# Running the first chunk's attention ahead of the others, with filler multiplications in its waits

## The edit

- The four orders of layer 1 are replaced. Chunk 0's attention mostly goes ahead of chunk 1's, and chunk 0's shared block is its first, not its fifth.
- Before the named stages of chunk 0, TensorE is given multiplications of ones by ones into bank 0, which nothing reads.
- Banks 4 to 7 serve the attention of every chunk, with `wo`, `turn3` and `logit` of chunk 0 on banks 2 and 3.
- `zav` gives sums and values transposed and spread over all 128 rows. `aturn` and its copy fall away, and the reciprocal covers 128x512 elements a chunk, not 128x64.
- Some signals become finer (each tile of a norm, each group of `exp`, each half of `div`, each fetch of chunk 0).
- In the routing, four shifted additions become one scan, and the pieces become eight, not nine.

```diff
-SHARED = 4
+SHARED = (0, 4, 4, 4)
 ORDER1 "DVE":
-        "combine:0 combine:1 max:0 combine:2 max:1 combine:3 div:0 add:0 div:1 route0:0 add:1 route1:0 max:2 "
...
+        "combine:0 combine:1 max:0 combine:2 div:0 combine:3 add:0 max:1 route0:0 route1:0 route2:0 route3:0 "
+        "route4:0 route5:0 hm:0 div:1 prod:1 route6:0 route7:0 add:1 prod:2 hm:1 prod:3 hm:2 hm:3 prod:4 hm:4 "
...
 ORDER1 "PE":
-        "turn2:0 q:0 score:0 turn2:1 q:1 mturn:0 score:1 scoreT:0 mturn:1 zav:0 scoreT:1 aturn:0 turn2:2 wo:0 "
-        "zav:1 q:2 turn3:0 aturn:1 logit:0 wo:1 score:2 g:0 u:0 g:1 turn3:1 mturn:2 logit:1 u:1 scoreT:2 g:2 u:2 "
-        "zav:2 g:3 gturn:0 e:0 aturn:2 u:3 e:1 turn2:3 wo:2 e:2 y:0 e:3 g:4 y:1 u:4 y:2 g:5 e:5 u:5 y:3 g:6 "
...
+        "turn2:0 q:0 score:0 mturn:0 scoreT:0 zav:0 wo:0 turn2:1 q:1 score:1 turn3:0 mturn:1 logit:0 scoreT:1 "
+        "g:0 u:0 zav:1 g:1 u:1 g:2 y:0 turn2:2 wo:1 q:2 gturn:0 u:2 g:3 e:1 u:3 g:4 e:2 u:4 e:3 y:1 turn3:1 e:4 "
...
+FILL = {"q": 4, "score": 2, "mturn": 8, "scoreT": 2, "zav": 2, "wo": 13, "turn3": 14, "logit": 2}
...
                     for g in range(HG):
-                        last = nc.scalar.activation(eT[:, g, :], bank[FIRST_BANK[n] + g][:, :], ACT.Exp, bias=keyoff[:, n:n + 1])
-                    last.then_inc(s.exp1_ready, 1)
+                        nc.scalar.activation(eT[:, g, :], bank[4 + g][:, :], ACT.Exp, bias=keyoff[:, n:n + 1]).then_inc(s.exp1_ready, 1)
...
             def divide(c):
...
+                half = [slice(h * CH // 2, (h + 1) * CH // 2) for h in range(2)]
+                v.wait_ge(s.av_mm, 2 * c + 1)
+                for h in range(2):
+                    last = nc.vector.reciprocal(rz1[:, half[h]], bank[4][:, half[h]])
+                step(last)
+                v.wait_ge(s.av_mm, 2 * c + 2)
...
+                    nc.vector.tensor_tensor(aT1[:, half[h]], bank[5][:, half[h]], rz1[:, half[h]], ALU.mult).then_inc(s.at1_ready, 1)
...
-                    running(rb, rc, 1)
+                    step(nc.vector.tensor_tensor_scan(rd[:, t, :].rearrange("p t e -> p (t e)"), reset,
+                                                      rb[:, t, :].rearrange("p t e -> p (t e)"), 0.0, ALU.mult, ALU.add))
                 elif piece == 5:
-                    running(rc, rd, 2)
-                    running(rd, rc, 4)
-                    running(rc, rd, 8)
...
                 elif stage == "zav":
...
-                            at = (j % 2 * HG + g) * VW
-                            last = mm(bank[FIRST_BANK[n] + j // 2][:, at:at + VW], cut(eT[:, g, :], j), Vd[:, n * HG + g, :])
...
+                    for g in range(HG):
+                        pe.wait_ge(s.exp1_ready, HG * n + g + 1)
+                        last = mm(group(bank[4], g), vmask, eT[:, g, :])
+                    last.then_inc(s.av_mm, 1)
+                    for g in range(HG):
+                        last = mm(group(bank[5], g), Vd[:, n * HG + g, :], eT[:, g, :])
+                    last.then_inc(s.av_mm, 1)
...
             for stage, n in order1("PE"):
+                if n == 0:
+                    for k in range(FILL.get(stage, 0)):
+                        mm(bank[0][:, :], onesb[:, :], warm_b[:, :])
                 stage1(stage, n)
```

More of the change, by code:

```diff
@@ L40 @@
 HG = H1 // 4
-VW = KV + HG
 SCALE = 2.5
@@ L153 @@
 WARM2 = 40
+FILL = {"q": 4, "score": 2, "mturn": 8, "scoreT": 2, "zav": 2, "wo": 13, "turn3": 14, "logit": 2}
 BOUNDED = "the tables are clamped and add up whole tiles of at most NT*P rows"
 PACK_A = {"ident": P, "ctxT": B * KV, "attn0_w": 4 * C, "cols": 6, "order8": E0, "bo0": C, "tri": P, "base": TPB * E0}
-PACK_B = {"attn1_w": 4 * C, "gate1T": E1, "gbias": E1, "blk4": HG, "vmask": VW, "minus": P, "below": NG * NG, "bo1": C}
+PACK_B = {"attn1_w": 4 * C, "gate1T": E1, "gbias": E1, "blk4": HG, "vmask": KV, "minus": P, "reset": TPB * E1, "below": NG * NG, "bo1": C}
 def xattn_moe_kernel(nc, a, out):
@@ L217, in xattn_moe_kernel @@
         qT = sb("qT", [C, 2, CH])
-        attn1 = sb("attn1", [P, TPB, C])
         aT1 = sb("aT1", [C, CH])
-        rz1 = sb("rz1", [P, 2, 2 * HG, HG])
+        rz1 = sb("rz1", [C, CH])
         sg = sb("sg", [P, NT, E1])
@@ L259, in xattn_moe_kernel @@
         minus = part(pack_b, PACK_B, "minus")
+        reset = part(pack_b, PACK_B, "reset")
         below = part(pack_b, PACK_B, "below").rearrange("p (g h) -> p g h", g=NG)
@@ L286, in xattn_moe_kernel @@
         Kd = sb("Kd", [C, B, HG, KV])
-        Vd = sb("Vd", [P, B * HG, VW])
+        Vd = sb("Vd", [P, B * HG, KV])
         maskrow = sb("maskrow", [P, B, HG, KV], BF16)
@@ L413, in xattn_moe_kernel @@
         s.at1_ready = sem("at1_ready")
-        s.at1_mm = sem("at1_mm")
         s.wo_mm = sem("wo_mm")
@@ L421, in xattn_moe_kernel @@
         s.exp1_ready = sem("exp1_ready")
-        s.aT1_ready = sem("aT1_ready")
         s.av_mm = sem("av_mm")
@@ L444, in xattn_moe_kernel @@
         s.fetched = [sem(f"fetched{b}") for b in range(B)]
+        s.fetched0 = [sem(f"fetched_first{t}") for t in range(TPB - 1)]
         s.ln_stats = [sem(f"ln_stats{k}") for k in range(4)]
         s.ln_var = [sem(f"ln_var{k}") for k in range(4)]
-        s.ln_eps = [sem(f"ln_eps{k}") for k in range(4)]
-        s.ln_pow = [sem(f"ln_pow{k}") for k in range(4)]
+        s.ln_step = [sem(f"ln_step{k}") for k in range(4)]
         s.ln_rstd = [sem(f"ln_rstd{k}") for k in range(4)]
@@ L482, in rows_of @@
             return row.unsqueeze(1).broadcast_to([P, n, row.shape[1]])
-        FIRST_BANK = (4, 0, 4, 4)
+        WO_BANK = (2, 6, 6, 6)
+        TURN_BANK = (3, 7, 7, 7)
         GATE_BANK = (3, 5, 5, 5)
@@ L502, in block @@
             c, r = divmod(n, N1)
-            own = r if r < SHARED else R1 if r == SHARED else r - 1
+            own = r if r < SHARED[c] else R1 if r == SHARED[c] else r - 1
             rows = P if own < R1 else I1
-            return c, r, own, rows, n - c - (r > SHARED)
+            return c, r, own, rows, n - c - (r > SHARED[c])
         def xT_slot(k, b):
@@ L583, in normalise @@
                 for j in range(TPB):
-                    last = nc.scalar.activation(normal(k, b)[:, j, :], x[:, b * TPB + j, :], ACT.Identity,
-                                                bias=shift_of[:, ln(k, b), j:j + 1], scale=rstd[:, ln(k, b), j:j + 1])
-                last.then_inc(s.xn_ready[k], 1)
+                    nc.scalar.activation(normal(k, b)[:, j, :], x[:, b * TPB + j, :], ACT.Identity, bias=shift_of[:, ln(k, b), j:j + 1],
+                                         scale=rstd[:, ln(k, b), j:j + 1]).then_inc(s.xn_ready[k], 1)
             def copy_xT(k, b, n):
@@ L700, in stage1 @@
                         act_e.wait_ge(s.q_mm, n)
-                    copy_xT(2, n, FIRST_BANK[n])
+                    copy_xT(2, n, 4)
                 elif stage == "qcopy":
@@ L705, in stage1 @@
                         act_e.wait_ge(s.st1_mm, n - 1)
-                    nc.scalar.activation(qT[:, n % 2, :], bank[FIRST_BANK[n] + 1][:, :], ACT.Identity, bias=bq1s[:, :],
+                    nc.scalar.activation(qT[:, n % 2, :], bank[5][:, :], ACT.Identity, bias=bq1s[:, :],
                                          scale=float(D1) ** -0.5).then_inc(s.qT_ready, 1)
@@ L711, in stage1 @@
                         act_e.wait_ge(s.st1_mm, n)
-                    nc.scalar.copy(mT[:, :], bank[FIRST_BANK[n]][:, :]).then_inc(s.mT_ready, 1)
+                    nc.scalar.copy(mT[:, :], bank[4][:, :]).then_inc(s.mT_ready, 1)
                 elif stage == "exp":
@@ L719, in stage1 @@
                     for g in range(HG):
-                        last = nc.scalar.activation(eT[:, g, :], bank[FIRST_BANK[n] + g][:, :], ACT.Exp, bias=keyoff[:, n:n + 1])
-                    last.then_inc(s.exp1_ready, 1)
[L722 to L725, removed]
-                    nc.scalar.copy(aT1[:, :], bank[FIRST_BANK[n] + 3][:, :]).then_inc(s.aT1_ready, 1)
+                        nc.scalar.activation(eT[:, g, :], bank[4 + g][:, :], ACT.Exp, bias=keyoff[:, n:n + 1]).then_inc(s.exp1_ready, 1)
                 elif stage == "norm3":
@@ L732, in stage1 @@
                         act_e.wait_ge(s.xTl_ready, n)
-                    copy_xT(3, n, FIRST_BANK[n] + 3)
+                    copy_xT(3, n, TURN_BANK[n])
                 elif stage == "round":
@@ L737, in stage1 @@
                     act_e.wait_ge(s.lg1_mm, n + 1)
-                    nc.scalar.copy(tiles(sg, n), quarters(FIRST_BANK[n] + 2)[:, :, 0:E1]).then_inc(s.lg1_ready, 1)
+                    nc.scalar.copy(tiles(sg, n), quarters(WO_BANK[n])[:, :, 0:E1]).then_inc(s.lg1_ready, 1)
                 elif stage == "sg":
@@ L779, in rstd_of @@
                 pool.wait_ge(s.pool_step, 1)
-                nc.gpsimd.tensor_scalar(ve[:, own, :], mv[:, own, :, 1], EPS, None, ALU.add).then_inc(s.ln_eps[k], 1)
-                nc.gpsimd.tensor_scalar(nm[:, own, :], mv[:, own, :, 0], -1.0, None, ALU.mult).then_inc(s.ln_eps[k], 1)
```

(164 more changed lines are left out.)

## The program it belongs to

```python
x = x + _L0_xattn_ref(_layernorm(x), ctx, ...)      # 1 head
x = x + _L0_ffn_ref(_layernorm(x), ...)             # 8 experts, the best one per token
x = x + _L1_xattn_ref(_layernorm(x), ctx, ctx, mask, ...)   # 16 heads of 8
x = x + _L1_ffn_ref(_layernorm(x), ...)
# _L1_xattn_ref: softmax(q k / sqrt(8)) v per head, then @ Wo + bo
# _L1_ffn_ref: 16 experts of 96 hidden columns; sigmoid scores + bias, best 2 of 4 groups,
#   best 4 experts, weights normalised and scaled by 2.5;
#   y = sum_e combine[n,e] * (silu(x w1_e) * (x w3_e)) @ w2_e, plus one shared expert
```

## Baseline

| what | value |
|---|---|
| time, median of 3 (range) | 330.31 us (329.96 to 333.98) |
| time of the profiled execution | 327.58 us |
| its span | 325.7 us |
| TensorE busy | 273.4 us (84%) |
| VectorE busy | 189.1 us (58%) |
| ScalarE busy | 160.5 us (49%) |
| GpSimd busy | 155.4 us (48%) |

### Profiler output for the unedited kernel

How to read it: one execution, slowest core, us unless ns; L and a number is a source line. 1 busy time by engine, 2 the same in 40 slices (tenths; PEclk the granted TensorE clock), 3 DMA queues, 4 the chain that set the end, 5 groups by cost and what they waited for, 6 DMA issues and landing times.

```text
span 325.7 us, 5068 instructions
## 1 busy us (share of the span) xinstructions
PE 273.4 (84%) x1574; PEld 213.4 (65%) x1575; DVE 189.1 (58%) x606; ACT 160.5 (49%) x324; POOL 155.4 (48%) x182
## 2 busy tenths in 40 slices
PE   7799552699880788699689989999989999899993
PEld 7678442699730457487467668768857866587871
DVE  5567642244414273125975895647997599855551
ACT  2946415765502433625653555476436754454541
POOL 6723877591078843122201655532336834456451
PEclk9999755599997576758795999999999999999998
DMA  7940017578311000000000000000000000000000
GB/s 241 418 179 3 25 48 202 135 200 239 97 40 41 24 24 2 0 0 2 0 0 3 0 0 1 2 0 34 1 0 3 0 32 2 2 0 32 0 2 32
DMA packets 15372, 16.85 MB, mean 52 GB/s; under 512 B 2146, under 2 KB 13010, under 8 KB 15090
## 3 DMA queue, kind: packets, MB, share of 16 engines
q1 hardware_dynamic: 9520, 11.62, 11.2%
q10 hardware_dynamic: 4802, 2.80, 2.8%
q0 software_dynamic: 1024, 2.10, 2.2%
HBM read 11.93 MB, written 4.59 MB: 51 GB/s over the span
## 4 chain that ended last, share of the span: by engine, by line
PE 31%; issue 14%; POOL 14%; DVE 9%; ACT 6%; SPq 4%; DMA 3%; POOLq 1%; DVEq 0%; ACTq 0%
PE bank L1173 28%; POOL lring L863 10%; POOL xn L798 3%; SPq L542 2%; SPq L536 2%; ACT eT L720 2%; ACT xn L584 2%; DVE act L1150 2%; PE bank L1185 2%; DMA xs<-sorted_x 1%; DVE hm L1161 1%; DVE route L1116 1%; DMA sorted_x<-xn,slot 1%; DVE route L1068 1%; PE bank L1405 1%
## 5 line engine op out<-in xcount | busy, mean ns | idle before, releaser
L863 POOL TENSOR_TENSOR lring<-hm,hring 128x512 fp32r<-128x512 f32 (+1 forms) x52 | 67.7, 1302 | 82.8 <-ACT hring L756 82.8
L750 ACT ACTIVATE act<-bank 128x512 f32<-128x512 f32 (+1 forms) x52 | 31.0, 597 | 37.2 <-PE bank L1173 36.8
L1150 DVE TENSOR_TENSOR act<-act,bank 128x512 f32<-128x512 f32 x48 | 32.9, 686 | 28.1 <-PE bank L1173 26.6
L1173 PE MATMUL bank<-xTh,gu1h 128*128 128x512 f32 (+1 forms) x104 | 44.8, 430 | 1.7 <-DVE act L1150 1.3
L756 ACT CAST hring<-hm 128x512 fp32r<-128x512 f32 (+1 forms) x52 | 32.2, 619 | 27.3 <-DVE hm L1161 26.3
L584 ACT ACTIVATE xn<-x,shift_of,rstd 128x128 f32<-128x128 f32 x64 | 26.3, 485 | 35.8 <-POOL shift_of L785 27.7
L1173 PE MATMUL bank<-xTh,gu1l 128*128 128x512 f32 (+1 forms) x104 | 41.7, 401 | 0.0
L1173 PE MATMUL bank<-xTl,gu1h 128*128 128x512 f32 (+1 forms) x104 | 41.5, 399 | 0.0
L1161 DVE TENSOR_TENSOR hm<-act,bank 128x512 f32<-128x512 f32 (+1 forms) x52 | 35.7, 686 | 9.1 <-PE bank L1173 6.0
L1173 PEld LDWEIGHTS bank<-xTh,gu1h 128*128 128x128 f32 (+1 forms) x104 | 19.8, 190 | 10.1 <-DVE act L1150 3.2
L1185 PE MATMUL bank<-pack_a,xn 128*128 128x128 f32 x64 | 12.3, 325 | 16.1 <-ACT xn L584 15.9
(11 more groups left out here) (219 smaller groups left out, 536.5 us busy)
## 6 DMA issues: line engine op xcount, KB each, us to landing
w<-in_w SPq DMA_DIRECT2D x23, 129.0 KB, 2.5
wf<-in_gu SPq DMA_DIRECT2D x1, 1632.0 KB, 15.0
xs<-sorted_x SPq DMA_DIRECT2D x23, 64.0 KB, 2.3
sorted_y<-ys ACTq DMA_DIRECT2D x11, 128.0 KB, 3.0
x<-in_x SPq DMA_DIRECT2D x4, 256.0 KB, 4.8
w<-in_w SPq DMA_DIRECT2D x1, 1024.0 KB, 9.5
out_x<-x SPq DMA_DIRECT2D x4, 256.0 KB, 2.0
w<-in_w SPq DMA_DIRECT2D x1, 768.0 KB, 14.7
```

Source lines behind the costliest of these rows:

```text
L750: nc.scalar.activation(act[0:m, n % 4, :], bank[0][0:m, :], ACT.Silu).then_inc(s.act_ready1, 1)
L863: nc.gpsimd.tensor_tensor(lring[0:m, n % 4, :], hm[0:m, n % 4, :], hring[0:m, n % 4, :].bitcast(F32), ALU.subtract).then_inc(s.hml_ready, 1)
L1150: nc.vector.tensor_tensor(act[:, n % 4, :], act[:, n % 4, :], bank[1][:, :], ALU.mult).then_inc(s.prod_ready1, 1)
L1173: return nc.tensor.matmul(dst, lhsT, rhs, start=start, stop=stop, skip_group_check=True)
```

## Forecast, written ahead of the run

The prediction took the second attention's dependent chain, not dense TensorE work, as the bound. From 330.3 us it took 20 (dense part sooner) and 2 (transposed form) and added 3 (taken back): 311 us, range 302 to 321 us.

## On the chip

Run time went down by 7.1%.

The changed kernel takes 309.07 us (median of 10 runs, 304.84 to 313.97) against 332.81 us for the kernel before in the same runs (328.02 to 339.57). The ratio is 0.929, with a 95% interval of 0.923 to 0.935. The profiled span falls from 325.7 to 305.9 us. Executions of one kernel differ by some per cent, the longer ones mostly at a lower granted clock, and the ratios and intervals here compare only the shorter ones, so they can differ from the quotient of two medians. The traces differ already in the first layer, which no kernel here changes in substance: layer 1's first normalisation starts between 102.23 and 115.69 us, with a mean granted clock over the first 50 us of 0.86 in the earliest and 0.68 in the latest.

A forecast was written before the change was run, and what follows sets the result against it.

The forecast's parts named there:

- The kernel is bound by the dependent chain, not by TensorE's work, up to the dense part: Second attention's dependent chain bounds the kernel; from 180 us the multiplications left set the end, so an earlier dense start saves equally.
- The first expert multiplication comes 17 to 19 us sooner.: Chunk 0 running alone to its first gate product, shared block before routing is done: first expert multiplication 17 to 19 us sooner.
- The dense part starts some 20 us sooner.: Routing pieces no longer wait behind other chunks, though chunk 1's division stands between: dense multiplications start some 20 us sooner.
- The clock.: In chunk 0's waits, filler multiplications should hold TensorE's clock, granted at 0.62 and 0.76 from 125 to 180 us before.
- The transposed form saves 2 us over later chunks, the longer reciprocal and stalls take back 3 us.: Later chunks: no transpose and copy, fewer wider products, perhaps 2 us saved; 3 us taken back, reciprocal estimated at 3.2 us a chunk.
- The strongest way to be slower: After the first chunk, waits on division and routing keep the clock near 0.62 until chunk 3: about 334 us; slower chance 0.03.

## Looking back

### Why the prediction was right in its sum and wrong in how it split

The main cause of the 18.7 us saved between layer 1's first normalisation and the end is twofold: the new order of the stages, and TensorE's clock in the attention ahead of the expert blocks. The order by itself, with neither filler nor the new form of the weighted values, shortened that stretch from 222.4 to 215.5 us (6.9 us). Filler by itself, in the old order, shortened it to 213.7 and 215.8 us in two traces (8.7 and 6.6 us), although it only adds multiplications: from the normalisation to the first expert multiplication the granted clock was 0.76 and 0.82 instead of 0.63. Filler and the new form together, in the old order, brought 214.7 us (7.7 us). All together brought 203.7 us, 4.1 us more than 6.9 and 7.7.

That surplus is little beside the 2.1 us by which two traces of one kernel differ, and it does not come from the chain. Up to the first spreading of gate weights the order saved 10.4 us without filler and new form, at the low clock (70.9 to 60.5), and 9.0 us with both, at the high one (58.9 to 49.9). The surplus lies behind, where the old order with filler and the new form took 155.8 us and the changed kernel 153.7 us. There TensorE waited 2.81 us in the old order for a product that stood behind a reciprocal on VectorE, which may be a part of it.

The forecast of 311 us took 19 us off 330.3 us. Measured were 309.07 us; the traced executions differ by 19.8 us, the medians of ten by 23.7 us. That the sum came so near is partly luck, since two of its terms missed in opposite directions, as follows.

*The kernel is bound by the dependent chain, not by TensorE's work, up to the dense part, and by the multiplications after it.* Right about where the gain lies. From the first spreading of gate weights to the end, eight traces of seven kernels took 150.3 to 155.8 us; ahead of it they took 49.9 to 70.9 us, and the gain is in the second number alone. But ahead of it TensorE's own work counted too: in the kernel before it was busy for 39.86 of the 48.44 us from the first normalisation to the first expert multiplication, at a mean clock of 0.63. In the changed kernel it was busy for 31.28 of 35.86 us, filler included, at 0.87.

*The first expert multiplication comes 17 to 19 us sooner.* Wrong: it came 13.7 us sooner (138.09 instead of 151.77 us), 12.6 us counted from the first normalisation. The term amounts to 29 to 31 us for the chain of one chunk, taken from 48.4 us; it is 35.9 us. The chain starts at half clock: TensorE idled 6.60 us before the first transpose (102.78 us), and the granted clock was 0.50 until after 107 us. And the filler overshoots: chunk 0's second normalisation is done at 131.83 us (130.18 + 1.65), but TensorE is in filler until its transpose can start at 133.74 us. Some 1.9 us of that wait are the filler's own.

*The dense part starts some 20 us sooner.* Nearly right: 22.05 us by the first spreading of gate weights, 21.0 us counted from the first normalisation. What the term before lacked came back between the two, where the routing is: they lie 14.1 us apart instead of 22.5 us. From its first row on VectorE to the end of its last, chunk 0's routing took 13.0 us (136.80 to 149.83) instead of 19.0 us (150.30 to 169.30), although chunk 1's reciprocal of 3.36 us still stands inside it.

*The clock.* The prediction named the filler as what should hold the clock, but gave it no term of its own and booked the sooner start to the order. That step failed. With the order alone the granted clock was 0.50, 0.64 and 0.50 in the windows from 106 to 142 us and the kernel took 322.34 us; with the filler put back but the old form of the values it took 315.64 us, and with the new form and no filler 313.39 us. Filler and new form in part replace each other: by the traces either one removes 8.6 or 9.6 us of the 11.8 us that both remove. Added where filler was present, the new form brought only 3.2 us (206.9 to 203.7), so by an estimate from these traces some 6.4 of its 9.6 us without filler came by way of the clock. By the medians of whole executions the new form brought 8.9 us without filler and 6.6 us with it, so that share stays open.

The Trainium skill, "TensorE: Matmul & The Clock Gate", section "What's actually happening", says that the default state is throttled and that activity releases the throttle. The traces of the new order agree, with 0.50 from 106 to 118 us without filler and 0.93 with it. The kernel before fits it less well: from 138 to 146 us TensorE counts as busy without a gap, at 0.50.

*The transposed form saves 2 us over later chunks, the longer reciprocal and stalls take back 3 us.* About right as a net only: 1 us more was forecast, and the stretch from the first spreading to the end grew by 2.2 us. No saving shows there: with the old form put back, filler and order kept, it took 153.0 us instead of 153.7 us, and what the form saved lay ahead of it (53.9 to 49.9 us). The 7.04 us of the old product, from which the saving was estimated, were measured at half clock; in chunk 3 of the kernel before the same product took 3.66 us at full clock, and the wide products in its place took 1.92 us in chunk 2 of the changed kernel. The reciprocal was estimated at 3.2 us a chunk and measured 3.37 us. The old form had two of 0.36 us a chunk, so the growth was some 2.6 us, not near 3.

*The strongest way to be slower*, a clock near 0.62 until chunk 3, did not come: the clock was 0.94 from 125 to 152 us and 1.00 afterwards.

Not separated: within what is called the order here, the shared block put first, the finer signals, the banks and the scan were not tried one by one.

### What to carry to other kernels

Where a dependent chain runs ahead of dense work, read the granted clock over the chain before crediting a reordering: the order by itself was worth 6.9 us of 18.7, and filler by itself, in the old order, 6.6 and 8.7 us. A duration read at half clock is not the price at full clock: the old attention product took 7.04 us at the one and 3.66 us at the other. Filler in waits that exist anyway is a cheap way to hold the clock, but its count has to end before the wait does; here the longest one ran on for 1.9 us. Two means that both raise the clock need not add up (8.6 and 9.6 us one by one, 11.8 us together, by the traces), so test them together and apart.

### What the runs showed of the hardware

A TensorE that counts as busy can still be at half clock. In the kernel before it was busy for all of the 8 us from 138 to 146 us (the profile models where multiplications end), most of them in the products of 36 columns, and the granted clock stayed at 0.50:

```profile
138.00:142.00 4.00, 4.00 (x21) 4.00 (x20) 1.68 (x10) 0.59 (x3) 1.70 (x4) 0.50 0.00 0
142.00:146.00 4.00, 4.00 (x15) 3.17 (x15) 1.11 (x3) 1.10 (x3) 0.00 (x0) 0.50 0.00 0
```

The 32 products of 36 columns took 7.04 us there. The 32 of chunk 3, from 222.77 us on, took 3.66 us at a clock of 1.00.

Products with 32 weight columns into different quarters of the output rows ran side by side. In the old order with filler and new values, at a clock of 1.00:

```profile
129.78 1.07 PE L1164 MATMUL bank<-eT,pack_b 128*32 128x512 f32 x8
130.66 1.04 PE L1164 MATMUL bank<-eT,Vd 128*32 128x512 f32 x8
...
141.91 1.13 PE L1164 MATMUL bank<-xT,pack_b 128*128 128x512 f32 x2
```

Four such products (eight rows of the trace) took 1.07 us, where a single full product of the same 512 columns (two rows) took 1.13 us. The Trainium skill, "TensorEngine Tiling (Array Packing)", section "Tiling Modes", says that tiles operate independently and can multiply in parallel; these rows agree.
